# One VectorE instruction for both heads: the second masking and the leaky of a pair as 128x1024 in place of two of 128x512

## The chip, the core and the metric

The kernel runs on one core of a Trainium2 chip. The metric is the device time of one execution in microseconds (us), as the median of several runs. The profile shows one execution of its own, with the five engines (TensorE is PE for matmuls and PEld for weight loads, VectorE is DVE, ScalarE is ACT, GpSimd is POOL, SyncE is SP).

## The reference

Four graph layers follow each other over x (16 batches x 512 nodes x 64 features), with a residual and a layer norm after each. The second one, a graph attention with 8 heads, is where nearly all of the time goes, and where the change is:

```python
def gat_layer(x, graph, W, b):
    h = x @ W
    s = jnp.einsum('bnd,bmd->bnm', h, h) * graph
    s = jnp.where(s == 0.0, NEG_INF, s)
    a = jax.nn.softmax(s, axis=2)
    return jnp.einsum('bnm,bmd->bnd', a, h) + b
heads = jax.vmap(lambda W, b: gat_layer(flow_x, graph, W, b))(Wh, bh)
...
x = jax.nn.leaky_relu(cat, negative_slope=0.01)
out = gat_layer(x, graph, W_out, b_out)
```

So for 16 batches x 8 heads, and then for one output head per batch, a 512x512 score matrix is multiplied by the graph, its zeros become minus infinity, and a softmax is taken over each row. The results of the eight heads go through a leaky ReLU. The last layer is another attention, over the leaky sum of two vectors.

## The kernel before

The heads are worked off two at a time. A **pair** is two heads of one batch (kind "H", 64 pairs), the output heads of two batches ("O", 8 pairs), or the last layer of two batches ("L", 8 pairs). A pair has four **steps** t = 0 to 3, one for each block of 128 rows of the score matrix; a step works on both heads, h = 0 and 1, with a tile of 128x512 for each. The list ORDER fixes in which order the pairs come, and each engine has a loop over the steps in its own instruction stream, written out in full; engines meet by semaphores. A step g goes through the engines like this:

- PE computes the scores into banks 0 and 1 (L942, L944, L946). It waits for the maxima of the step before, since the banks are then free.
- DVE multiplies by the graph and takes the row maximum (L1312, one for each head: the tile sc and the column mx). Then it does the **second masking** (L1367, one for each head): ex = (sc == 0) - sc, with both inputs in SBUF.
- POOL makes the bias ng of the exponential from the two maxima with three small operations (pb L561, pn L562, ng L566).
- ACT takes the exponential of ex with bias ng into pr, and its row sums (L746, one for each head). It waits for ng and for the masking of its head. In its stream the copies pT_all (L712) of the step before last stand ahead of it, and the step's other copies behind it.
- PE transposes pr two steps later (L815, with the identity), ACT copies the transposed tiles (L712), and PE multiplies them with the features (L1071).

Some steps carry more. At t = 0, DVE does the **leaky** of the pair three back (L1327, one instruction for each head: hf = max(0.01 hf, hf)), between the maxima and the second masking. Once in each batch ("sides", the table SIDES), at t = 0, ACT casts the transposed x of a coming batch (L649) behind its exponentials, and DVE subtracts it (L1230) in step t = 1. Once for two batches (the table EDGE), also at t = 0, ACT makes the copies L787 and L790, and DVE follows with L1338 at t = 1. At t = 1 ACT casts the features of the next pair (L654), and DVE subtracts them at t = 2 (L1235), ahead of the masking.

Of the kernel before, what the change touches and what calls it, by code (L numbers as in the profile page):

```python
# [5 lines left out]
ALU = mybir.AluOpType  # L6
# [42 lines left out]
def kind(j):  # L49

    return ORDER[j][0] if 0 <= j < len(ORDER) and ORDER[j] else None


def index(j):

    return ORDER[j][1]


def real_step(g):

    return T * RANK[g // T] + g % T
# [82 lines left out]
def gnn_stack_program(nc, x, adj, iv, W1, b1, W2, b2, Wh, bh, Wo, bo, W_l2, W_l3, a_l3, bias_l3, out):  # L144
    with ExitStack() as ctx:
        def sb(name, shape, dt=F32):
            return ctx.enter_context(nc.sbuf_tensor(name, shape, dt))

        def sem(name):
            return ctx.enter_context(nc.semaphore(name))  # L150
# [55 lines left out]
        sc = sb("sc", [P, 4, N])  # L206
        ex = sb("ex", [P, 4, N])
# [24 lines left out]
        zz = hf  # L232
# [81 lines left out]
        h_mx = sem("h_mx")  # L314
        h_w = sem("h_w")
        h_pb = sem("h_pb")
        h_ng = sem("h_ng")
        h_E = sem("h_E")
# [10 lines left out]
        h_z = sem("h_z")  # L329
        h_lr = sem("h_lr")  # L330
# [767 lines left out]
        def _(dve):  # L1098
# [189 lines left out]
            for g in range(STEPS_ALL):  # L1288
                j, t = divmod(g, T)
                f = g % 2  # L1290
                if kind(j):
                    a = real_step(g)
                    if a >= 2:
                        dve.wait_ge(h_ng, a - 1)
                    if kind(j) == "L":
# [4 lines left out]
                        for h in range(2):  # L1300
                            dve.wait_ge(h_S, 2 * a + h + 1)
                            if a >= 2:
                                dve.wait_ge(h_E, 2 * (a - 2) + h + 1)
                            dve.scalar_tensor_tensor(out=ex[:, 2 * f + h, :], in0=ed_bc[:, h, :],  # L1304
                                                     scalar=es_col[:, q % 2, t, h:h + 1], in1=banks[h][:, :],
                                                     op0=ALU.add, op1=ALU.max).then_inc(h_w, 1)
# [7 lines left out]
                if t == 2 and kind(j - 2) == "H":  # L1314
                    i = index(j - 2)
# [6 lines left out]
                    dve.tensor_tensor(pxn[:, :], banks[4][:, :], rcbc, ALU.mult).then_inc(h_pxn, 1)  # L1322
                if t == 0 and kind(j - 3) == "H":
                    i = index(j - 3)
                    for h in range(2):
                        dve.wait_ge(h_z, 2 * i + h + 1)
                        dve.scalar_tensor_tensor(out=zz[:, h, :], in0=zz[:, h, :], scalar=0.01, in1=zz[:, h, :],  # L1327
                                                 op0=ALU.mult, op1=ALU.max).then_inc(h_lr, 1)
                if t == 2 and kind(j + 1) == "H":
                    features_low(index(j + 1))  # L1330
                if g - 1 in SIDES:
# [1 line left out]
                if g - 1 in EDGE:  # L1333
                    q = EDGE[g - 1]
                    dve.wait_ge(l_ev, 2 * q + 2)
                    if q >= 1:
                        dve.wait_ge(l_lr, 2 * q)
                    dve.scalar_tensor_tensor(out=edge_lo, in0=edge_hi.bitcast(F32), scalar=slope[:, 2:3],  # L1338
                                             in1=edge[:, q % 2, :], op0=ALU.mult, op1=ALU.add).then_inc(l_lo, 1)
# [11 lines left out]
                if t == 3 and kind(j - 2) == "O":  # L1351
                    dve.wait_ge(o_ov, OL_RANK[j - 2] + 1)
                    dve.scalar_tensor_tensor(out=z[:, :], in0=z[:, :], scalar=0.01, in1=z[:, :],
                                             op0=ALU.mult, op1=ALU.max).then_inc(o_lk, 1)
                if kind(j) == "L":
                    a = real_step(g)
# [3 lines left out]
                                                 ALU.mult, ALU.max, mx2[:, f, h:h + 1]).then_inc(h_mx, 1)  # L1360
                if kind(j) in ("H", "O"):
                    a = real_step(g)
                    for h in range(2):
                        dve.wait_ge(h_mx, 2 * a + h + 1)
                        if a >= 2:
                            dve.wait_ge(h_E, 2 * (a - 2) + h + 1)
                        dve.scalar_tensor_tensor(out=ex[:, 2 * f + h, :], in0=sc[:, 2 * f + h, :], scalar=0.0,  # L1367
                                                 in1=sc[:, 2 * f + h, :], op0=ALU.is_equal, op1=ALU.subtract)\
                           .then_inc(h_w, 1)
                if t == 0 and kind(j - 1):  # L1370
                    n = RANK[j - 1]
                    dve.wait_ge(h_E, 8 * n + 8)
# [14 lines left out]
                if g - 1 in PROP_W:  # L1387
                    q = PROP_W[g - 1]
                    dve.wait_ge(p_w_pe, q + 1)
                    for m in range(T):  # L1390
                        xs = x_two(q)[:, m, :]
                        ins = dve.scalar_tensor_tensor(out=xs, in0=banks[6][:, m * P:(m + 1) * P],
                                                       scalar=dinv[:, m:m + 1], in1=xs, op0=ALU.mult, op1=ALU.add)
# [19 lines left out]
                if 3 <= j < 3 + T and t == 3:  # L1413
                    dve.wait_ge(s_at2_hi, j - 2)
                    dve.scalar_tensor_tensor(out=AT_lo[:, j - 3, :], in0=AT[:, j - 3, :], scalar=dinv[:, j - 3:j - 2],
                                             in1=AT_hi[:, j - 3, :].bitcast(F32), op0=ALU.mult,
                                             op1=ALU.subtract).then_inc(s_at2_lo, 1)
# [27 lines left out]
```

## Time and profile before

| | us |
|---|---|
| median of 3 runs | 1467.03 (1466.84 to 1468.83) |
| the profiled execution, its own time | 1468.59 |
| its span, first to last instruction | 1466.8 |
| PE busy in the span | 1366.8 (93%) |
| DVE busy | 1169.0 (80%) |
| ACT busy | 1045.5 (71%) |
| POOL busy | 434.1 (30%) |

The mean granted clock of TensorE was 0.989 of full speed over the span. Busy time is the time in which an engine has an instruction under way; a busy share is a mean over stages, so the start (to some 180 us, the first graph layer), the long middle with its steps, and the end (from some 1300 us, where the last pairs run alone) have to be read apart.

### The profile page before, as it was taken

What the parts mean: (1) busy time and instruction counts of PE and PEld (TensorE: products, weight loads), DVE (VectorE), ACT (ScalarE), POOL (GpSimd) and SP (SyncE); (2) the same over time, 40 slices, a digit from 0 to 9 for tenths busy, and PEclk for the clock granted to TensorE, in tenths of its full rate; (3) what the DMA queues carried; (4) which work ended last, traced back from release to release, by engine and by line L of the source; (5) the groups of instructions that cost most, each with busy time, mean ns of one, the idle gap of its engine ahead of it and who ended that gap; (6) DMA issues with size and microseconds to landing.
All of it is one profiled execution on the core that took longest, in us unless ns stands there. A gap on an engine that the chain in (4) does not pass through costs nothing. (4 is left out here: it accounts for less than half of the span.)

```text
span 1466.8 us, 25755 instructions
## 1 busy us (share of the span) xinstructions
PE 1366.8 (93%) x7605; PEld 745.9 (51%) x7605; DVE 1169.0 (80%) x2615; ACT 1045.5 (71%) x2479; POOL 434.1 (30%) x1089
## 2 busy tenths in 40 slices
PE   5999989999999999999999999999999999999875
PEld 5675644445545555545454545454545554554453
DVE  3324389998898989898989898989898889987654
ACT  3212278888877888788878887888788878886533
POOL 1030034343333332333233323333234323331200
PEclk9999999999999999999999999999999999999998
DMA  8100000000000000001000100001000100010000
GB/s 151 21 1 0 0 8 23 16 23 16 16 16 23 15 23 23 9 23 30 23 9 16 38 16 16 15 23 30 8 23 9 44 9 15 16 38 15 23 8 22
DMA packets 44345, 31.29 MB, mean 21 GB/s; under 512 B 31904, under 2 KB 33440, under 8 KB 44208
## 3 DMA queue, kind: packets, MB, share of 16 engines
q1 hardware_dynamic: 42224, 28.99, 7.4%
q8 instruction: 63, 1.03, 0.3%
q10 hardware_dynamic: 1984, 0.66, 0.2%
q14 instruction: 74, 0.61, 0.1%
HBM read 27.24 MB, written 2.39 MB: 20 GB/s over the span
## 5 line engine op out<-in xcount | busy, mean ns | idle before, releaser
L746 ACT ACTIVATE pr<-ex,ng 128x512 f32<-128x512 f32 x576 | 411.8, 719 | 178.4 <-POOL ng L566 145.2
L1312 DVE CUSTOM_DVE_ANT_0 sc<-bank,A 128x512 f32<-128x512 f32 x576 | 373.3, 685 | 104.9 <-PE bank L946 87.4
L1367 DVE SCALAR_TENSOR_TENSOR ex<-sc 128x512 f32<-128x512 f32 x576 | 371.6, 686 | 0.0
L712 ACT COPY pT_all<-bank 128x512 f32<-128x512 f32 x640 | 338.8, 581 | 25.3 <-PE bank L815 25.0
L815 PE MATMUL bank<-ident,pr 128*128 128x128 f32 x2560 | 347.2, 278 | 9.6 <-ACT pT_all L712 9.5
L815 PEld LDWEIGHTS bank<-ident,pr 128*128 128x128 f32 x2560 | 275.8, 141 | 130.8 <-issue 111.6
L561 POOL TENSOR_SCALAR pb<-mx 128x2 f32<-128x2 f32 x288 | 139.7, 485 | 676.0 <-DVE mx L1312 642.9
L1071 PE MATMUL bank<-pT_all,xd 128*64 128x512 f32 x1024 | 262.1, 611 | 0.0
L942 PEld LDWEIGHTS bank<-x_st_all,hr 64*128 64x128 f32 x512 | 47.7, 183 | 221.7 <-issue 151.7
L942 PE MATMUL bank<-x_st_all,hr 64*128 64x512 f32 x512 | 127.8, 495 | 24.3 <-DVE mx L1312 24.2
L562 POOL TENSOR_SCALAR pn<-mx 128x2 f32<-128x2 f32 x288 | 144.6, 502 | 0.0
L746 ACT ACTIVATION_READ_ACCUMULATOR pr<-ex,ng 128x1 f32 x576 | 110.3, 192 | 0.0
L946 PE MATMUL bank<-x_st_all,hr 64*128 64x512 f32 x512 | 101.7, 392 | 0.0
L944 PE MATMUL bank<-x_st_all,hl 64*128 64x512 f32 x512 | 101.6, 392 | 0.0
L566 POOL TENSOR_TENSOR ng<-pb,pn 128x2 f32<-128x2 f32 x288 | 89.6, 311 | 24.0
L1071 PEld LDWEIGHTS bank<-pT_all,xd 128*64 128x64 f32 x1024 | 56.3, 135 | 79.3 <-issue 78.4
L1327 DVE SCALAR_TENSOR_TENSOR hf<-hf 128x512 f32<-128x512 f32 x128 | 82.6, 687 | 2.8 <-ACT hf L727 2.8
L727 ACT ACTIVATE hf<-bank,bh_col 128x512 f32<-128x512 f32 x128 | 81.7, 696 | 2.3 <-PE bank L955 2.3
L955 PE MATMUL bank<-z,v_st_all 64*128 64x512 f32 x256 | 70.5, 622 | 7.7 <-DVE hl L1235 7.3
L1088 PE MATMUL bank<-hf,wo_all 128*64 128x512 f32 x256 | 68.9, 616 | 3.5 <-ACT gTs L758 3.5
L746 ACT ACTIVATE pr<-sc,ng 128x512 f32<-128x512 f32 x64 | 45.8, 718 | 32.5 <-POOL ng L558 32.3
L1071 PE MATMUL bank<-pT_all,G 128*64 128x512 f32 x256 | 64.6, 610 | 0.0
(183 smaller groups left out, 1677.2 us busy)
## 6 DMA issues: line engine op xcount, KB each, us to landing
hb<-rc_rows SPq DMA_DIRECT2D x128, 128.0 KB, 2.9
ed_bc<-ed_rows SPq DMA_DIRECT2D x16, 256.0 KB, 3.4
G<-in_x_dram SPq DMA_DIRECT2D x4, 512.0 KB, 9.2
X<-in_x_dram SPq DMA_DIRECT2D x4, 512.0 KB, 6.8
out_dram<-X SPq DMA_DIRECT2D x32, 64.0 KB, 1.9
A<-in_adj_dram SPq DMA_DIRECT2D x4, 256.0 KB, 4.9
rc_rows<-rrow SPq DMA_DIRECT2D x64, 4.0 KB
v_st_all<-in_L_gnn_Wh_dram ACTq DMA_DIRECT2D x4, 128.0 KB, 5.9
```

The costliest lines, as they stand in the source:

```text
L561: pool.tensor_scalar(pb[:, f, :], mx2[:, f, :], 0.0, GROW, ALU.is_equal, ALU.mult).then_inc(h_pb, 1)
L562: pool.tensor_scalar(pn[:, f, :], mx2[:, f, :], -GROW, None, ALU.mult).then_inc(h_pb, 1)
L566: pool.tensor_tensor(ng2[:, f, :], pb[:, f, :], pn[:, f, :], ALU.add).then_inc(h_ng, 1)
L712: act.copy(pT_all[:, n % 2, h, :, tq * P:(tq + 1) * P], banks[2 + h][:, :].rearrange("p (m c) -> p m c", m=T)).then_inc(h_pt, 1)
L746: act.activation(pr[:, 2 * f + h, :], (sc if kind(j) == "L" else ex)[:, 2 * f + h, :], ACT.Exp, bias=ng2[:, f, h:h + 1], scale=GROW if kin ...
L815: return pe.transpose(to, of, ident[0:parts, 0:parts])
L942: pe.matmul(banks[h][:, :], left_hi[side[h]], right_hi[side[h], :], start=True, stop=False)
L944: pe.matmul(banks[h][:, :], left_lo[side[h]], right_hi[side[h], :], start=False, stop=False)
L946: pe.matmul(banks[h][:, :], left_hi[side[h]], right_lo[side[h], :], start=False, stop=True)\
L1071: mm = pe.matmul(banks[4][h * D:(h + 1) * D, :], val, pT_all[:, n % 2, h, m, :], start=(m == 0), stop=(m == T - 1))
L1312: dve.tensor_tensor_reduce(sc[:, 2 * f + h, :], banks[h][:, :], A[:, t, :], 1.0, LOWEST, ALU.mult, ALU.max, mx2[:, f, h:h + 1]).then_inc(h ...
L1367: dve.scalar_tensor_tensor(out=ex[:, 2 * f + h, :], in0=sc[:, 2 * f + h, :], scalar=0.0, in1=sc[:, 2 * f + h, :], op0=ALU.is_equal, op1=AL ...
```

## The change

The two instructions of the second masking in a step of an H or O pair become one over both heads, and so do the two of the leaky. Each one waits for what both had waited for, and raises its semaphore by 2 at its end, where each of the two had raised it by 1.

```diff
-                    for h in range(2):
-                        dve.wait_ge(h_z, 2 * i + h + 1)
-                        dve.scalar_tensor_tensor(out=zz[:, h, :], in0=zz[:, h, :], scalar=0.01, in1=zz[:, h, :],
-                                                 op0=ALU.mult, op1=ALU.max).then_inc(h_lr, 1)
+                    dve.wait_ge(h_z, 2 * i + 2)
+                    dve.scalar_tensor_tensor(out=zz[:, :, :], in0=zz[:, :, :], scalar=0.01, in1=zz[:, :, :],
+                                             op0=ALU.mult, op1=ALU.max).then_inc(h_lr, 2)
...
-                    for h in range(2):
-                        dve.wait_ge(h_mx, 2 * a + h + 1)
-                        if a >= 2:
-                            dve.wait_ge(h_E, 2 * (a - 2) + h + 1)
-                        dve.scalar_tensor_tensor(out=ex[:, 2 * f + h, :], in0=sc[:, 2 * f + h, :], scalar=0.0,
-                                                 in1=sc[:, 2 * f + h, :], op0=ALU.is_equal, op1=ALU.subtract)\
-                           .then_inc(h_w, 1)
+                    dve.wait_ge(h_mx, 2 * a + 2)
+                    if a >= 2:
+                        dve.wait_ge(h_E, 2 * (a - 2) + 2)
+                    both = slice(2 * f, 2 * f + 2)
+                    dve.scalar_tensor_tensor(out=ex[:, both, :], in0=sc[:, both, :], scalar=0.0, in1=sc[:, both, :],
+                                             op0=ALU.is_equal, op1=ALU.subtract).then_inc(h_w, 2)
```

The place of the instructions in DVE's stream stays, and the streams of PE, ACT, POOL and SP don't change in the loop. DVE's stream before, at a step t = 0 and the two after it, in a batch's "sides" (ISA is the masking with maximum and the reading of its result, hf is the tile of the leaky, ex of the second masking):

```order
L1312 ISA mx 128x1
L1327 SCALAR_TENSOR_TENSOR hf<-hf 128x512 x2
L1367 SCALAR_TENSOR_TENSOR ex<-sc 128x512 x2
L1375 RECIPROCAL h_rc<-h_ls 128x8
L1312 ISA sc,mx<-bank,A 128x512
L1312 ISA mx 128x1
L1312 ISA sc,mx<-bank,A 128x512
L1312 ISA mx 128x1
L1230 TENSOR_TENSOR x_st_all<-bank,x_st_all 128x512
L1367 SCALAR_TENSOR_TENSOR ex<-sc 128x512 x2
L1267 TENSOR_REDUCE st_ssq<-G 128x8
```

The same place now:

```order
L1312 ISA mx 128x1
L1326 SCALAR_TENSOR_TENSOR hf<-hf 128x1024
L1366 SCALAR_TENSOR_TENSOR ex<-sc 128x1024
L1373 RECIPROCAL h_rc<-h_ls 128x8
L1312 ISA sc,mx<-bank,A 128x512
L1312 ISA mx 128x1
L1312 ISA sc,mx<-bank,A 128x512
L1312 ISA mx 128x1
L1230 TENSOR_TENSOR x_st_all<-bank,x_st_all 128x512
L1366 SCALAR_TENSOR_TENSOR ex<-sc 128x1024
L1267 TENSOR_REDUCE st_ssq<-G 128x8
```

At t = 0 four instructions in a row with both inputs in SBUF have become two; what stands before and behind them is the same.

## Rows read from the trace of the kernel before

**Rows 1.** Busy time of each engine in the middle, 200 to 1300 us, and the granted clock.

```profile
core 0: us, PE busy (x) PEld busy (x) DVE busy (x) ACT busy (x) POOL busy (x), PEclk, DMA share, GB/s
200.00:1300.00 1100.00, 1058.83 (x6231) 553.34 (x6230) 986.16 (x2251) 898.05 (x2169) 382.08 (x955) 1.00 0.07 20
```

**Rows 2.** What PE waited for, 200 to 1300 us: total us, times, longest.

```profile
PE bank L942 <- DVE mx L1312: 20.8, 25, 1.3
...
PE bank L1088 <- ACT gTs L758: 3.5, 3, 1.5
...
PE bank L815 <- ACT pT_all L712: 2.4, 7, 0.7
PE bank L902 <- DVE x_st_all L1230: 1.6, 1, 1.6
```

**Rows 3.** DVE instructions by line and shape, count | busy us, mean ns | idle before.

```profile
L1367 DVE SCALAR_TENSOR_TENSOR ex<-sc 128x512 f32<-128x512 f32 x576 | 371.6, 686 | 0.0
...
L1171 DVE TENSOR_TENSOR X<-X,rstd 128x1024 f32<-128x1024 f32 x2 | 2.5, 1225 | 0.1
```

**Rows 4.** What DVE waited for, 200 to 1300 us: total us, times, longest.

```profile
DVE sc L1312 <- PE bank L946: 82.1, 98, 2.8
...
DVE x_st_all L1230 <- ACT x_st_all L649: 4.1, 13, 0.6
```

**Rows 5.** Timeline at a batch's sides: start us, us, engine, line, [idle before].

```profile
706.43 1.29 DVE L1327 SCALAR_TENSOR_TENSOR hf<-hf 128x512 f32<-128x512 f32 x2
706.61 0.60 POOL L561 TENSOR_SCALAR pb<-mx 128x2 f32<-128x2 f32 x1 [2.26 <-DVE mx L1312]
...
707.17 0.64 POOL L562 TENSOR_SCALAR pn<-mx 128x2 f32<-128x2 f32 x1
707.64 1.29 DVE L1367 SCALAR_TENSOR_TENSOR ex<-sc 128x512 f32<-128x512 f32 x2
...
707.89 0.49 POOL L566 TENSOR_TENSOR ng<-pb,pn 128x2 f32<-128x2 f32 x1
...
708.50 0.72 ACT L746 ACTIVATE pr<-ex,ng 128x512 f32<-128x512 f32 x1 [1.46 <-POOL ng L566]
...
709.92 0.56 ACT L649 CAST x_st_all<-bank 128x512 fp32r<-128x512 f32 x1
...
710.50 0.23 POOL L562 TENSOR_SCALAR pn<-mx 128x2 f32<-128x2 f32 x1
710.52 0.69 DVE L1230 TENSOR_TENSOR x_st_all<-bank,x_st_all 128x512 fp32r<-128x512 f32 x1 [0.29 <-ACT x_st_all L649]
...
710.81 0.20 POOL L566 TENSOR_TENSOR ng<-pb,pn 128x2 f32<-128x2 f32 x1
...
714.28 0.50 PE L942 MATMUL bank<-x_st_all,hr 64*128 64x512 f32 x2 [0.50 <-DVE mx L1312]
```

**Rows 6.** What ACT waited for, 200 to 1300 us: total us, times, longest.

```profile
ACT pr L746 <- issue: 32.2, 45, 1.5
```

**Rows 7.** Timeline at an EDGE step and the two behind it.

```profile
678.95 0.58 ACT L790 CAST AT<-bank 128x512 fp32r<-128x512 f32 x1
...
679.66 0.75 DVE L1338 SCALAR_TENSOR_TENSOR AT<-AT,slope 128x512 f32<-128x512 f32 x1
...
681.70 0.72 ACT L746 ACTIVATE pr<-ex,ng 128x512 f32<-128x512 f32 x1 [1.19 <-POOL ng L566]
...
683.72 0.69 DVE L1235 TENSOR_TENSOR hl<-bank,hr 128x512 fp32r<-128x512 f32 x1 [0.57 <-ACT hr L654]
...
684.33 1.28 DVE L1367 SCALAR_TENSOR_TENSOR ex<-sc 128x512 f32<-128x512 f32 x2
...
685.24 0.72 ACT L746 ACTIVATE pr<-ex,ng 128x512 f32<-128x512 f32 x1
...
688.08 1.04 ACT L712 COPY pT_all<-bank 128x512 f32<-128x512 f32 x2
...
688.78 1.11 PE L815 MATMUL bank<-ident,pr 128*128 128x128 f32 x8 [0.28 <-ACT pT_all L712]
```


## The prediction, made before the changed kernel ran

> **What bounds the kernel now.** I read the busy times of the middle first. In the 1100 us from 200 to 1300 us PE is busy for 1058.8 us, at the full granted clock, DVE for 986.2 and ACT for 898.1 [rows 1]. So PE is the bound, and at most 41 us can be had there by feeding it better. DVE is the next one, not the first.
>
> The waits say the same from the other side. DVE waits for PE's scores 98 times, 82.1 us in all [rows 4]: whatever DVE saves ahead of such a wait only makes the wait longer. PE waits for a maximum of DVE 25 times, 20.8 us in all; for a copy of ACT that frees the transpose's bank 7 times (2.4 us); for a copy of ACT ahead of L1088 3 times (3.5 us); and once for L1230 [rows 2]. These few places decide what this change is worth. I followed them back in the timeline. Of the 13 times that DVE's L1230 waits for ACT's cast L649 [rows 4], DVE doesn't wait again before PE waits for DVE: 12 times at L942, as at 714.28 us [rows 5], and once at L902 [rows 2]. The other 13 of the 25 start from a wait of DVE for PE.
>
> **What the change takes from DVE.** Two instructions of 128x512 take 1.29 us from the start of the first to the end of the second [rows 5], one takes 0.686 [rows 3]. So the second starts 0.604 after the first, and the next instruction 1.208 after it. The trace has no 128x1024 of this operation; the nearest row is the 128x1024 tensor-tensor on SBUF, 1.225 us [rows 3]. With the same overlap of 0.08 at its end, the next instruction starts 1.143 after it. The saving is 0.065 us for each of 288 maskings (576 instructions, [rows 3]) and 64 leakys, 22.9 us of DVE's time in all. From below the saving is 0 (a wide one costs as much as the two), from above 0.15 (the whole of what a 128x512 takes beyond the 0.539 that the second 512 columns cost). I take 0.065.
>
> The Trainium skill, "VectorE: DVE Perf Modes", section on the errata of SBUF sources, says that the fixed latency is paid once for each instruction, and gives 58 cycles of it at 0.96 GHz. An estimate by that page is 0.060 us an instruction, 21 us in all. By the page's rule alone, with DVE as what paces the kernel, the time would fall by all of that; what speaks against this is PE's busy time, above.
>
> Of the 22.9 us the path gets little. Each of the 13 waits of PE at L942 that start from a wait of DVE for PE has one masking in its chain: 13 x 0.065 = 0.8 us.
>
> **What the change does to POOL.** This is where it costs. Look at the step t = 0 in the timeline [rows 5]. POOL's first small operation (L561) starts 0.18 us after the leaky, takes 0.60 and ends at 707.21, 0.09 after the first leaky half ends (706.43 + 0.686 = 707.12). The second (L562) ends at 707.81, 0.09 after the second half (707.72). The third (L566) ends at 708.38, just behind the first half of the masking (708.33). The same operations one step later, beside a DVE that is idle or reads PSUM, take 0.23 and 0.20 (710.50 and 710.81), and L566 ends 0.28 after L562. So each POOL operation waits out the DVE instruction with two SBUF inputs that runs when it comes, and gets its turn at the boundary. The change halves the number of boundaries. Worked out for this step: the wide leaky runs from 706.43 to 707.66, L561 ends at 707.74; the wide masking has started at 707.57 and runs to 708.80, so L562 ends at 708.89; L566 finds the way free and ends 0.28 later, at 709.17. Before it was 708.38: ng comes 0.79 us later at each t = 0 with a leaky. The exponential at 708.50 waited for ng (idle 1.46), so it comes 0.79 later too. At an ordinary step without leaky L561 is 0.54 later, but L562 no longer waits (0.23 for 0.64): 0.1 later.
>
> That a wide instruction keeps POOL out for its whole length is read from narrow ones, so the bounds are 0 (POOL slips in within it) and 0.79. The Trainium skill, "SBUF — State Buffer", section "Who interferes with whom", says that a VectorE instruction with two SBUF inputs and a GpSimd one that reads SBUF exclude each other for the whole instruction; by this page the upper bound holds. The rows above show it for the narrow ones, with 0.60 for 0.23.
>
> **What it does to the exponential.** Both heads' maskings now end at 1.225 instead of the first at 0.686: where the exponential waits for the masking and not for ng, it is 0.54 later. That is 45 times in the middle (waits put down to no engine, [rows 6]), mostly at t = 2, where L1235 stands ahead of the masking and ng is ready early.
>
> **Where lateness reaches PE.** PE transposes a step's pr two steps later, and in most places that leaves over 1 us; there both delays are hidden by the exponential's lead, and if that cover were gone each would cost its 0.5 to 0.8. Three kinds of places have none:
> - *Sides.* ACT's cast L649 stands behind the late exponentials, so it comes 0.79 later; DVE's L1230 already waits for it (0.29) and comes 0.79 later; behind it stand one masking (0.065 less), the maxima, and PE's L942, which already waits. 0.79 - 0.065 = 0.72 each, 13 times: 9.4 us.
> - *EDGE.* L790 ends at 679.53, L1338 starts at 679.66 [rows 7]. With L790 0.79 later, and 0.05 from its end to the start of L1338 as between L649 and L1230 [rows 5], L1338 starts at 680.37, 0.71 later. The masking starts behind it at 681.03 and ends at 682.25, the exponential starts some 0.1 after that, 0.65 later than at 681.70. L1235 waits for the cast behind it (0.57) and comes 0.65 later; the next masking starts at 684.98 and ends at 686.21, its exponential starts at 686.3 instead of 685.24: 1.06 later. ACT has no gap from there to the copies at 688.08, for which PE waits at 688.78. EDGE comes six times before 1300 us, and six of the 7 waits for that copy [rows 2] are these: 6 x 1.06 = 6.4 us.
> - *L1088.* PE waits 3 times for the copy gTs [rows 2], which stands behind the exponential of t = 1. There the masking's end counts: 3 x 0.54 = 1.6 us.
>
> The start and the end, where PE also waits at a few steps, I take as nothing: the same small delays and savings, well under 1 us each way.
>
> **Sum.** 9.4 + 6.4 + 1.6 - 0.8 = 16.6 us slower. The profiled execution took 1468.59, so the like of it would take 1485.2; it lay 1.56 above the median of 1467.03, so the median goes to 1483.6. I say 1483.
>
> **The rivals.**
> - *The delays are absorbed.* POOL and ACT have time (382 and 898 of 1100 us busy, [rows 1]), and if POOL's turn comes early enough, or a stall at one place shortens the next, only a few of the 22 places cost. Against it: each of the chains starts from a wait that is there already. With the sides at a quarter (2.3) and the rest at nothing, less 0.8: 1468.5, no change that can be measured.
> - *Faster: DVE paces more of the loop than I give it, and POOL slips in.* If POOL is not kept out longer by the wide instruction, the costs at the sides and at EDGE fall away, and the 25 waits at L942 each lose what DVE saved since its last restart, one to three instructions: 25 x 0.065 to 0.2, or 1.6 to 5 us. Time 1462 to 1465.4. It decides where L561 beside a wide instruction still takes 0.6 us. All of PE's waits for DVE gone would be the end of it. The extreme, by the rule on the fixed latency, is 22.9 us less, 1444; PE's 41 us of idle time leave room for it in sum, but not at those places.
> - *Slower still.* The 45 late exponentials and the t = 0 ones meet more than the 22 places, since ACT's stream gets tighter at every pair. If the sides' delay carries the next masking's exponential (0.79 + 0.54) through to PE, 13 x 0.54 = 7 more: 1490.
> - *The wide instruction costs 1.29, no saving.* The sum rises by 0.8 + 13 x 0.065 and by 0.13 at each late ng: about 4 more, 1487.
>
> **How the numbers follow.** The forecast case, with its costs at between a half and a full of each term, gets 0.62 (1475 to 1487). Slower still, the costlier wide one with it, 0.14. Absorbed 0.16. Faster 0.08, of which the extreme 0.02. No change means within 0.2% (2.9 us), about what a measurement of this kernel can tell. The range leaves out the far faster and the far slower ends: 1466 to 1489; the likeliest case's own is 1475 to 1487. Slower 0.76, same 0.16, faster 0.08.
>
> **What would show it.** In the changed profile: L1366 near 1225 ns, next DVE instruction 1.14 after it; L561 at about 1.13 us where it took 0.60, L562 at about 1.2 at t = 0 and 0.23 elsewhere; ACT's wait for ng up; L1230's wait for L649 from 0.3 to 1.1 each, PE's wait at L942 behind it up by 0.7; PE's waits for pT_all near 9 us. DVE busy falls by about 23 us while the span grows. The prediction is wrong if L561 stays at 0.6, if L649 isn't later against the leaky before it, or if PE's waits at these 22 places don't grow.

## The result, and the profile after

| | before | after |
|---|---|---|
| median of 4 runs each, us | 1467.93 (1466.84 to 1469.27) | 1495.43 (1492.60 to 1498.75) |
| profiled execution, us | 1468.59 | 1498.75 |
| its span, us | 1466.8 | 1496.9 |
| mean granted clock | 0.989 | 0.982 |

The ratio is 1.0188 with a 95% interval of 1.0171 to 1.0205: 27.5 us slower. The forecast was 1483, with a range that ended at 1489, so the sign was right and the size was not.

The first page of the profile, busy times over the span:

```profile
PE 1382.7 (92%) x7605; PEld 750.8 (50%) x7605; DVE 1158.8 (77%) x2263; ACT 1046.5 (70%) x2479; POOL 523.0 (35%) x1089
```

POOL's busy time grew by 89 us with the same 1089 instructions, so its operations got longer. DVE's fell by 10.2 us, where the prediction said 23. The groups by line and shape (count | busy us, mean ns | idle before), of DVE and then of POOL, answer to [rows 3]:

```profile
L1366 DVE SCALAR_TENSOR_TENSOR ex<-sc 128x1024 f32<-128x1024 f32 x288 | 352.6, 1224 | 11.8 <-issue 0.5
L1326 DVE SCALAR_TENSOR_TENSOR hf<-hf 128x1024 f32<-128x1024 f32 x64 | 78.2, 1222 | 7.0 <-ACT hf L727 6.9
```

```profile
L561 POOL TENSOR_SCALAR pb<-mx 128x2 f32<-128x2 f32 x288 | 241.4, 838 | 621.5 <-DVE mx L1312 580.6 <-ACT pr L746 40.2
```

The wide masking takes 1.224 us, as forecast. What [rows 3] don't have is the idle time ahead of it: 11.8 us, where it was 0.0. L561 takes 0.838 us in the mean; before, it took 139.7 us in all, 0.485 each.

What the engines waited for from 200 to 1330 us (total us, times, longest), PE first, then DVE, then ACT. They answer to [rows 2, 4, 6], whose window is 30 us shorter. Two rows of the kernel before over this same window stand last:

```profile
PE bank L942 <- DVE mx L1312: 20.4, 25, 1.5
PE bank L815 <- ACT pT_all L712: 10.0, 14, 1.2
...
PE bank L1088 <- ACT gTs L758: 5.0, 3, 1.9
PE bank L815 <- DVE x_st_all L1230: 4.1, 10, 0.6
```

```profile
DVE x_st_all L1230 <- ACT x_st_all L649: 12.8, 13, 1.1
DVE hl L1235 <- ACT hr L654: 10.7, 19, 1.1
DVE sc L1312 <- POOL ng L566: 9.8, 17, 0.6
```

```profile
ACT pr L746 <- POOL ng L566: 123.9, 110, 2.3
ACT pr L746 <- issue: 68.7, 82, 2.1
```

```profile
PE bank L942 <- DVE mx L1312: 21.4, 26, 1.3
ACT pr L746 <- POOL ng L566: 134.5, 132, 2.1
```

L1230's wait went from 0.3 to 1.0 us each. PE's wait for the copy pT_all went from 2.4 to 10.0 us, and a new wait is there, PE's transposes behind L1230 (4.1 us, 10 times), which no step of the prediction had. PE's three waits at L1088 grew by 0.5 us each. The exponential waits for the masking (named "issue") 82 times, 68.7 us in all; before it was 45 times and 32.2 us [rows 6]. Its wait for ng, which the prediction said would go up, fell from 134.5 us (132 times) to 123.9 (110 times): at many steps the masking, and not POOL, is now what comes last. DVE's maxima wait 17 times for the late ng, one more wait that no step named. And PE's wait at L942 did not grow, though the prediction said "up 0.7": PE loses the time ahead of it.

A batch's sides, the timeline (start us, us, engine, line, [idle before]) that answers to [rows 5]:

```profile
721.81 1.22 DVE L1326 SCALAR_TENSOR_TENSOR hf<-hf 128x1024 f32<-128x1024 f32 x1
...
721.98 1.14 POOL L561 TENSOR_SCALAR pb<-mx 128x2 f32<-128x2 f32 x1 [2.08 <-ACT pr L746]
...
722.95 1.22 DVE L1366 SCALAR_TENSOR_TENSOR ex<-sc 128x1024 f32<-128x1024 f32 x1
723.08 1.17 POOL L562 TENSOR_SCALAR pn<-mx 128x2 f32<-128x2 f32 x1
...
724.33 0.20 POOL L566 TENSOR_TENSOR ng<-pb,pn 128x2 f32<-128x2 f32 x1
724.56 0.72 ACT L746 ACTIVATE pr<-ex,ng 128x512 f32<-128x512 f32 x1 [1.67 <-POOL ng L566]
...
725.99 0.56 ACT L649 CAST x_st_all<-bank 128x512 fp32r<-128x512 f32 x1
...
726.59 0.69 DVE L1230 TENSOR_TENSOR x_st_all<-bank,x_st_all 128x512 fp32r<-128x512 f32 x1 [1.03 <-ACT x_st_all L649]
...
727.42 0.27 PE L815 MATMUL bank<-ident,h_rc 128*8 128x128 f32 x1 [0.40 <-DVE x_st_all L1230]
...
728.49 0.72 ACT L746 ACTIVATE pr<-ex,ng 128x512 f32<-128x512 f32 x1 [0.45 <-issue]
...
730.28 0.50 PE L942 MATMUL bank<-x_st_all,hr 64*128 64x512 f32 x2 [0.46 <-DVE mx L1312]
...
736.75 1.94 PE L1071 MATMUL bank<-pT_all,xd 128*64 128x512 f32 x8
```

Read each row as its distance from the leaky. L561 takes 1.14 us for 0.60. L649 starts 4.18 us behind the leaky (before 3.49, so 0.69 later), L1230 4.78 (4.09), L942 8.47 (7.85, so 0.62 later), and PE's L1071 two steps on 14.94. Before, this L1071 stood at 720.41, 13.98 behind its leaky: one side costs 0.96 us, 0.62 up to L942 and 0.34 behind it. L942's own wait is 0.46, near the 0.50 of before, since PE has already stood 0.40 us at the transpose behind L1230, in the same chain.

### The profile page after: what moved, and what is told of

The parts are those of the page before. It is cut to its first block and busy times, and to the rows that moved or that the text cites. A ratio compares the mean times of both kernels' runs of the same rounds, so it can differ in the third digit from the quotient of the medians.

```text
span 1496.9 us, 25183 instructions
## 1 busy us (share of the span) xinstructions
PE 1382.7 (92%) x7605; PEld 750.8 (50%) x7605; DVE 1158.8 (77%) x2263; ACT 1046.5 (70%) x2479; POOL 523.0 (35%) x1089
## 5 line engine op out<-in xcount | busy, mean ns | idle before, releaser
L561 POOL TENSOR_SCALAR pb<-mx 128x2 f32<-128x2 f32 x288 | 241.4, 838 | 621.5 <-DVE mx L1312 580.6
L815 PE MATMUL bank<-ident,pr 128*128 128x128 f32 x2560 | 351.5, 280 | 17.7 <-ACT pT_all L712 17.3
L1366 DVE SCALAR_TENSOR_TENSOR ex<-sc 128x1024 f32<-128x1024 f32 x288 | 352.6, 1224 | 11.8 <-issue 0.5
L815 PEld LDWEIGHTS bank<-ident,pr 128*128 128x128 f32 x2560 | 277.3, 142 | 145.0 <-issue 133.8
L1071 PE MATMUL bank<-pT_all,xd 128*64 128x512 f32 x1024 | 263.1, 613 | 0.0
L942 PEld LDWEIGHTS bank<-x_st_all,hr 64*128 64x128 f32 x512 | 47.8, 183 | 222.2 <-issue 152.6
L942 PE MATMUL bank<-x_st_all,hr 64*128 64x512 f32 x512 | 127.8, 495 | 24.0 <-DVE mx L1312 23.8
L562 POOL TENSOR_SCALAR pn<-mx 128x2 f32<-128x2 f32 x288 | 127.3, 442 | 0.0
L1071 PEld LDWEIGHTS bank<-pT_all,xd 128*64 128x64 f32 x1024 | 56.5, 136 | 79.8 <-issue 78.4
L566 POOL TENSOR_TENSOR ng<-pb,pn 128x2 f32<-128x2 f32 x288 | 83.0, 288 | 24.0
L1326 DVE SCALAR_TENSOR_TENSOR hf<-hf 128x1024 f32<-128x1024 f32 x64 | 78.2, 1222 | 7.0 <-ACT hf L727 6.9
L955 PE MATMUL bank<-z,v_st_all 64*128 64x512 f32 x256 | 72.8, 641 | 8.1 <-DVE hl L1235 7.9
L1088 PE MATMUL bank<-hf,wo_all 128*64 128x512 f32 x256 | 68.9, 616 | 5.0 <-ACT gTs L758 5.0
L1071 PE MATMUL bank<-pT_all,G 128*64 128x512 f32 x256 | 64.6, 610 | 0.0
```

Source lines behind the costliest of these rows:

```text
L561: pool.tensor_scalar(pb[:, f, :], mx2[:, f, :], 0.0, GROW, ALU.is_equal, ALU.mult).then_inc(h_pb, 1)
L562: pool.tensor_scalar(pn[:, f, :], mx2[:, f, :], -GROW, None, ALU.mult).then_inc(h_pb, 1)
L566: pool.tensor_tensor(ng2[:, f, :], pb[:, f, :], pn[:, f, :], ALU.add).then_inc(h_ng, 1)
L815: return pe.transpose(to, of, ident[0:parts, 0:parts])
L942: pe.matmul(banks[h][:, :], left_hi[side[h]], right_hi[side[h], :], start=True, stop=False)
L1071: mm = pe.matmul(banks[4][h * D:(h + 1) * D, :], val, pT_all[:, n % 2, h, m, :], start=(m == 0), stop=(m == T - 1))
```

## The experiments

All ratios are against the kernel before, run in turn with it on the same chip; a median comes from 4 runs unless said otherwise.

**One half of the change each.** First the masking alone is wide: in the changed kernel, the leaky goes back to two instructions. The second kernel is the converse, with the leaky wide and the masking as before.

```diff
-                    dve.wait_ge(h_z, 2 * i + 2)
-                    dve.scalar_tensor_tensor(out=zz[:, :, :], in0=zz[:, :, :], scalar=0.01, in1=zz[:, :, :],
-                                             op0=ALU.mult, op1=ALU.max).then_inc(h_lr, 2)
+                    for h in range(2):
+                        dve.wait_ge(h_z, 2 * i + h + 1)
+                        dve.scalar_tensor_tensor(out=zz[:, h, :], in0=zz[:, h, :], scalar=0.01, in1=zz[:, h, :],
+                                                 op0=ALU.mult, op1=ALU.max).then_inc(h_lr, 1)
```

> Only the second masking is one instruction of 128x1024; the leaky stays two. First theory, POOL's turns: at t = 0 the first two bias operations still find the boundaries behind the two leaky halves, but the third finds the wide masking just started, and ng is 0.54 us late instead of 0.79. The signal of the masking is as late as in the changed kernel. So most of the 27.5 us stay: 18 to 25 us over the kernel before (ratio 1.012 to 1.017), L561's median still near 0.6 at t = 0 and 1.14 elsewhere. Rival, the wide leaky is what costs: under 8 us (ratio below 1.006).

> Only the leaky is one instruction of 128x1024; the masking stays two, each with its own signal. First theory, POOL's turns: at t = 0 ng is some 0.5 us late, at all other steps nothing changes, and the exponential's signals are as before. The sides cost 0.5 to 0.8 us each, 13 times, and EDGE little, since L1338 is late but the halves' signals are early: 6 to 11 us over the kernel before (ratio 1.004 to 1.008). Rival, the late signal of the second head's masking is all of it: no change (ratio 0.999 to 1.001).

Masking alone: 1491.40 us, ratio 1.0159 (1.0144 to 1.0174). Leaky alone: 1474.49, ratio 1.0040 (1.0025 to 1.0056). Most comes from the masking, and the two excesses add up to 0.0199, about the whole. The kernel with the wide leaky alone is the one that shows POOL's turn by itself, since its maskings are narrow and each raises its own signal:

```profile
709.16 1.22 DVE L1326 SCALAR_TENSOR_TENSOR hf<-hf 128x1024 f32<-128x1024 f32 x1
...
711.67 0.72 ACT L746 ACTIVATE pr<-ex,ng 128x512 f32<-128x512 f32 x1 [1.92 <-POOL ng L566]
```

From the leaky to the exponential it is 2.51 us here, for 2.07 before [rows 5]: 0.44 later by POOL alone.

**Two narrow instructions, but one signal at the end.** Of both pairs, the second instruction alone raises the semaphore, by 2. (For the leaky this delays nobody: PE, the only one to wait for it, waits for both halves in the kernel before too. So what follows is the masking's signal.) The POOL operations find the same boundaries as before. Once with the waits merged ahead of the first instruction, as the change has them:

```diff
-                    for h in range(2):
-                        dve.wait_ge(h_mx, 2 * a + h + 1)
-                        if a >= 2:
-                            dve.wait_ge(h_E, 2 * (a - 2) + h + 1)
-                        dve.scalar_tensor_tensor(...).then_inc(h_w, 1)
+                    dve.wait_ge(h_mx, 2 * a + 2)
+                    if a >= 2:
+                        dve.wait_ge(h_E, 2 * (a - 2) + 2)
+                    for h in range(2):
+                        ins = dve.scalar_tensor_tensor(...)
+                    ins.then_inc(h_w, 2)
```

> The instructions are those of the kernel before, two of 128x512 each, with the order and the boundaries for POOL unchanged; only the first of two no longer signals, and the second raises the semaphore by 2. First theory, POOL's turns: the bias is as early as before, and only exponentials that wait for the masking come 0.6 us later: at EDGE, 6 times up to 0.5, at L1088 up to 0.5 each, 2 to 7 us over the kernel before (ratio 1.001 to 1.005). Rival, the late signal for the first head is what costs, and POOL's lateness is hidden: 20 us or more (ratio over 1.013).

Measured: 1495.18 us, ratio 1.0182 (1.0165 to 1.0199). That is the whole slowdown, with narrow instructions and with L561 at a mean of 0.520 us. So POOL's turns are not needed for it: as the main cause they fall here. The two parts of this edit were then run apart. The late signal alone, each half with its own waits:

```diff
                     for h in range(2):
                         dve.wait_ge(h_mx, 2 * a + h + 1)
                         if a >= 2:
                             dve.wait_ge(h_E, 2 * (a - 2) + h + 1)
-                        dve.scalar_tensor_tensor(...).then_inc(h_w, 1)
+                        ins = dve.scalar_tensor_tensor(...)
+                    ins.then_inc(h_w, 2)
```

> The kernel before with its two narrow instructions and each one's own wait; only the first no longer signals and the second raises the semaphore by 2. Second theory, the signal: what the change costs is that the first head's exponential hears of its masking only when the second half is done, 0.6 us later, and that alone is nearly all of the 27 us: 20 to 27 us over the kernel before (ratio 1.014 to 1.018). Rival, the wait: a masking that stands right behind the maxima now waits for the second maximum to be read out, 0.1 to 0.2 us at a step, which DVE doesn't have; then this kernel, without that wait, is under 8 us over (ratio below 1.006).

And the merged waits alone, with a signal at the end of each half:

```diff
-                    for h in range(2):
-                        dve.wait_ge(h_mx, 2 * a + h + 1)
-                        if a >= 2:
-                            dve.wait_ge(h_E, 2 * (a - 2) + h + 1)
+                    dve.wait_ge(h_mx, 2 * a + 2)
+                    if a >= 2:
+                        dve.wait_ge(h_E, 2 * (a - 2) + 2)
+                    for h in range(2):
                         dve.scalar_tensor_tensor(...).then_inc(h_w, 1)
```

> The kernel before, two narrow instructions with a signal each, but the first one waits for what both had waited for (both maxima, both exponentials of two steps ago, both halves of the ACT result). Second theory, the signal: nothing to speak of, 0 to 4 us (ratio 1.000 to 1.003). Rival, the wait: 15 us or more (ratio over 1.010), with idle time of DVE ahead of the masking.

Late signal: 1491.40 us, ratio 1.0153 (1.0136 to 1.0170). Merged waits: 1476.74, ratio 1.0056 (1.0041 to 1.0071), more than the 4 us at most that were expected of them. The late signal by itself brings four fifths of the slowdown. The late signal's timeline at the sides, the same place as above (same columns):

```profile
715.82 1.29 DVE L1327 SCALAR_TENSOR_TENSOR hf<-hf 128x512 f32<-128x512 f32 x2
...
715.99 0.60 POOL L561 TENSOR_SCALAR pb<-mx 128x2 f32<-128x2 f32 x1 [2.27 <-DVE mx L1312]
...
717.03 1.29 DVE L1368 SCALAR_TENSOR_TENSOR ex<-sc 128x512 f32<-128x512 f32 x2
...
717.28 0.49 POOL L566 TENSOR_TENSOR ng<-pb,pn 128x2 f32<-128x2 f32 x1
...
718.49 0.72 ACT L746 ACTIVATE pr<-ex,ng 128x512 f32<-128x512 f32 x1 [1.46 <-DVE h_rc L1376]
...
719.91 0.56 ACT L649 CAST x_st_all<-bank 128x512 fp32r<-128x512 f32 x1
...
724.27 0.50 PE L942 MATMUL bank<-x_st_all,hr 64*128 64x512 f32 x2 [0.52 <-DVE mx L1312]
```

The bias ng ends at 717.77 here, as early as before, yet the exponential starts at 718.49: the second half of the masking ends at 718.32, and only then comes the signal. (The wait is put down to L1376; the instruction that the exponential needs is L1368.) From the leaky to the exponential it is 2.67 us; before it was 2.07 [rows 5], in the changed kernel 2.75. So two delays run side by side, the signal's and POOL's, and the later one decides. Either alone is enough to delay the exponential (0.60 by the signal, 0.44 by POOL); together they make 0.68, so POOL's adds 0.08 to what the signal costs already.

What merged waits do stands in DVE's own timeline. First the kernel before, between the second maximum and the masking, then the merged waits, then the changed kernel:

```profile
717.16 0.08 DVE L1312 DVE_READ_ACCUMULATOR2_ANT mx<- 128x1 f32 x1
717.16 0.69 DVE L1367 SCALAR_TENSOR_TENSOR ex<-sc 128x512 f32<-128x512 f32 x1
```

```profile
721.13 0.08 DVE L1312 DVE_READ_ACCUMULATOR2_ANT mx<- 128x1 f32 x1
721.25 0.69 DVE L1367 SCALAR_TENSOR_TENSOR ex<-sc 128x512 f32<-128x512 f32 x1
```

```profile
733.09 0.08 DVE L1312 DVE_READ_ACCUMULATOR2_ANT mx<- 128x1 f32 x1
733.27 1.23 DVE L1366 SCALAR_TENSOR_TENSOR ex<-sc 128x1024 f32<-128x1024 f32 x1
```

Before, the masking of the first half waits for the first maximum, long read, and starts together with the reading of the second. Now it needs the second one too, so it starts 0.12 us later with narrow instructions and 0.18 later when wide. That loses more than the 0.065 that the wide form saves, wherever the masking stands right behind the maxima. In sum the merged waits alone raised DVE's busy time from 1169.0 to 1180.6 us, since the reading no longer lies inside the masking, and its idle time ahead of the masking from 0.0 to 4.3.

**POOL's part by itself.** One POOL operation makes the bias in place of three, in the changed kernel and in the kernel before. Both leave out the replacement of a row maximum of zero.

```diff
-                        pool.tensor_scalar(pb[:, f, :], mx2[:, f, :], 0.0, GROW, ALU.is_equal, ALU.mult).then_inc(h_pb, 1)
-                        pool.tensor_scalar(pn[:, f, :], mx2[:, f, :], -GROW, None, ALU.mult).then_inc(h_pb, 1)
-                        pool.wait_ge(h_pb, biased)
                         if a >= 2:
                             pool.wait_ge(h_E, 2 * (a - 2) + 2)
-                        pool.tensor_tensor(ng2[:, f, :], pb[:, f, :], pn[:, f, :], ALU.add).then_inc(h_ng, 1)
+                        pool.tensor_scalar(ng2[:, f, :], mx2[:, f, :], -GROW, None, ALU.mult).then_inc(h_ng, 1)
```

> The changed kernel with one POOL operation for the bias instead of three; it leaves out the replacement of a maximum that is zero. POOL then needs one boundary, ng comes at t = 0 1.4 us earlier than in the changed kernel and long before the masking's end at all steps. First theory, POOL's turns: the cost is gone, 0 to 5 us over the kernel before or below it (ratio under 1.004). Second theory, the signal: only the 0.2 us at t = 0 by which ng came behind the masking's signal goes, 3 to 6 us of the 27: 20 to 25 us over the kernel before (ratio 1.013 to 1.017).

> The kernel before with the short bias of the eighth run (one POOL operation; it leaves out the replacement of a maximum that is zero). It is what the eighth run has to be held against. Second theory, the signal: with the bias out of the way in both, the wide instructions still cost nearly what they cost, 18 to 25 us between this and the eighth run, so this one lies at 1461 to 1468 (ratio 0.995 to 1.000). First theory, POOL's turns: the difference between the two shrinks to under 8 us, which this kernel could only show by being slower than 1478 (ratio over 1.007).

Wide: 1486.39 us, ratio 1.0119 (1.0101 to 1.0137). Before with the same: 1462.35, ratio 0.9956 (0.9939 to 0.9972). With POOL's chain this short the change still costs 24.0 us (1486.39 - 1462.35) of the 27.5. That leaves some 3.5 us to POOL's turns, or 0.0025 between the ratios (1.0188 less 1.0119 less what 0.9956 lies below 1), where each ratio is known to 0.0017: it isn't clear of nothing. The wide one came out just under the 1.013 that was expected.

**The casts ahead of the exponentials.** In ACT's stream at a sides or EDGE step, L649, L787 and L790 go ahead of the step's exponentials, in the changed kernel and in the one before:

```diff
+                if g in SIDES:
+                    side_high(SIDES[g])
+                if g in EDGE:
+                    q = EDGE[g]
...
+                    act.copy(edge[:, q % 2, :], banks[6][:, :]).then_inc(l_ev, 1)
...
+                    act.copy(edge_hi, banks[6][:, :]).then_inc(l_ev, 1)
                 if kind(j):
                     a = real_step(g)
                     n = RANK[j]
                     act.wait_ge(h_ng, a + 1)
...
-                if g in SIDES:
-                    side_high(SIDES[g])
...
-                if g in EDGE:
-                    q = EDGE[g]
```

> The changed kernel, with ACT's cast of the sides (L649) and its two copies of EDGE (L787, L790) put ahead of the exponentials of their step instead of behind them, so that DVE's L1230 and L1338 no longer hang on the late bias. First theory, the cost sits where DVE waits for these copies: the sides (some 1.15 us each by the difference of the two traces, 13 times) and EDGE (0.93, 6 times) go, some 20 us of the 27.5, and the sides gain beyond that since L1230's old wait goes too: 0 to 9 us over the kernel before (ratio 1.000 to 1.006), L1230's wait for L649 gone. Rival, ACT's stream is late at every pair and the stalls only move elsewhere: still 15 us or more over (ratio over 1.010).

> The kernel before, with ACT's cast of the sides and its two copies of EDGE ahead of the exponentials of their step, as in the fourth run. If the sides and EDGE are where DVE, and behind it PE, hang on a late exponential, the kernel before gains too: L1230's waits for L649 (0.3 us each, 13 times) and most of the 0.5 to 1.1 us that PE waits at L942 behind them go, 3 to 7 us less than before (ratio 0.995 to 0.998). Rival, those waits of PE are set by DVE's own work and not by the cast: no change (ratio 0.999 to 1.001).

Changed kernel with it: 1476.37 us, ratio 1.0053 (1.0038 to 1.0068), so 8.5 us are left of the 27.5. The kernel before with it: 1463.29 (5 runs), ratio 0.9965 (0.9951 to 0.9979). **This one beats both kernels.** Its sides, same columns:

```profile
703.66 1.29 DVE L1327 SCALAR_TENSOR_TENSOR hf<-hf 128x512 f32<-128x512 f32 x2
...
704.13 0.62 ACT L649 CAST x_st_all<-bank 128x512 fp32r<-128x512 f32 x1
...
707.36 0.69 DVE L1230 TENSOR_TENSOR x_st_all<-bank,x_st_all 128x512 fp32r<-128x512 f32 x1
...
711.12 0.50 PE L942 MATMUL bank<-x_st_all,hr 64*128 64x512 f32 x2
```

L649 starts 0.47 us behind the leaky, where ACT had waited for ng, in place of 3.49. L1230 and L942 have no wait ahead of them, and L942 comes 7.46 us behind the leaky for 7.85: 0.39 less, 13 times, 5.1 us, against 5.0 measured. The copies of EDGE, moved by the same edit, brought nothing that shows: the steps behind them are as long as before. On this order of ACT's stream the change still costs 13.1 us (1476.37 - 1463.29). By the lag of PE's transposes (the table below is made by it), the two profiles differ by 3.9 us at EDGE, 3.9 at the sides, 4.8 over ordinary steps and 1.6 at one drop of the clock, less 0.8 at the start and the end. So a cast moved ahead takes most of the sides' cost away, and doesn't make the merge pay.

**The leaky behind the masking.** On top of that kernel the leaky goes behind masking and reciprocal, so that the masking is not held back by it:

```diff
-                if t == 0 and kind(j - 3) == "H":
-                    i = index(j - 3)
-                    for h in range(2):
-                        dve.wait_ge(h_z, 2 * i + h + 1)
...
+                if t == 0 and kind(j - 3) == "H":
+                    i = index(j - 3)
+                    for h in range(2):
+                        dve.wait_ge(h_z, 2 * i + h + 1)
...
                 if t == 1 and kind(j - 3) in ("O", "L"):
```

> The seventh run's kernel (narrow instructions, ACT's casts ahead), with the leaky of t = 0 behind the masking and the reciprocal instead of ahead of the masking. The masking's signal comes 1.2 us earlier at t = 0 and the bias's third operation can find the way free: the exponential of t = 0 starts 0.3 to 0.5 us earlier. If that lateness still reached PE somewhere after the casts had been moved, 1 to 3 us less than the seventh run (ratio 0.994 to 0.996 to the kernel before); if it is hidden there by now, the same as the seventh run (0.996 to 0.997); if the maxima behind the leaky are pushed out, slower than it.

1463.82 us (10 runs), ratio 0.9965 (0.9956 to 0.9974): no different from the kernel without this step. An earlier masking at t = 0 buys nothing there.

## Why the prediction was right and where it was wrong

**Which step failed.** The sum did, in four terms. The sides were put at 0.72 us each and cost 0.97. The steps outside sides and EDGE were put at 0.8 us in all (1.6 for L1088, less the saving) and cost 4.0. Places where TensorE's clock drops and the start and end were put at nothing, and cost 7.6 and 1.4 in the profiled execution. And the cause that the prediction gave for the sides, POOL's turns alone, is not what decides there: the late signal brings their whole cost by itself.

**What bounds the kernel: right in the main.** The sides and EDGE, 17.2 us by the table below, are places where PE waits along a chain that starts with a late exponential. The rest isn't all of this kind.

**The wide instruction's own price: right; DVE's saving: wrong.** 1.224 us was measured for the forecast 1.225, and the next instruction 1.14 behind (721.81 to 722.95). The Trainium skill, "VectorE: DVE Perf Modes", section on the errata of SBUF sources, has a fixed latency of 58 cycles paid once per instruction; the trace agrees, with 0.065 us saved for each pair. The 22.9 us of saving did not come, though. DVE's busy time fell by 10.2 us and its idle time before the masking rose by 11.8. The saving of "0.065 us for each of 288 maskings" took the merged waits as free. They cost 11.6 us of busy time by the kernel that has them alone (so 23 less 11.6 is near the 10.2 measured), and the idle time ate the rest.

**POOL's turns: the mechanism right, the place in the sum wrong.** "L561 at about 1.13 us where it took 0.60" was measured as 1.14, L562 as 1.17. At this step ng ends 2.72 us behind the start of the leaky, for 1.95 before: 0.77 later, against 0.79. The Trainium skill, "SBUF — State Buffer", section "Who interferes with whom", has the exclusion last for the whole instruction; by that rule the trace agrees, since L561 starts 0.17 us behind the start of the wide leaky and ends 0.09 behind its end. But the sum gave the sides to POOL alone and used the signal's 0.54 only elsewhere. At the sides the signal alone brings the exponential 0.60 later, and the kernel with the late signal shows it. The two are parallel, and with both wide POOL's is the larger by under 0.1. That the forecast 0.79 for L649 lay near the measured 0.69 is in part luck, since 0.60 comes without POOL.

**The sides: the term was mis-sized.** 0.72 us each was forecast. The row of L649 came 0.69 later for 0.79, and L942 0.62 later for 0.72. What was left out stands behind L942: 0.34 more at the side shown, 0.96 in all. At t = 1 the exponential waits for the wide masking again (0.45, "issue"), and ACT's copies behind it hold up PE's next transposes and L1071. This is read from the timeline and was not tried by itself. The rival "slower still" had this mechanism, with 0.54 each. To see what each kind of place cost, I took the start of PE's transposes of each of the 320 steps in both profiles and summed by how much the lag between them grew. The span grew by 30.2 us:

| | measured, us | forecast |
|---|---|---|
| 12 sides without a drop of the clock | 11.7 (0.97 each) | 0.72 each |
| 6 EDGE places | 5.5 (0.92 each) | 1.06 each |
| 4 places where the clock dropped, a side's own cost among them | 7.6 | nothing |
| other steps, L1088 among them (3 x 0.52) | 4.0 | 1.6 - 0.8 |
| start and end | 1.4 | nothing |

The same sums for the kernels with one part each, against the kernel before (us, one profile each; places with a drop of the clock, the start and the end left out), say which part costs where:

| | sides | EDGE | other steps |
|---|---|---|---|
| late signal alone | 11.9 | 5.8 | 0.4 |
| merged waits alone | -0.6 | 0.0 | 4.0 |
| wide leaky alone (POOL's turn) | 3.4 | -1.5 | -0.1 |

So the sides and EDGE are the late signal's, and the ordinary steps, where the prediction saw a small gain, are the merged waits'.

**EDGE: right in kind, a little less in size.** The places of [rows 7], as they are now:

```profile
689.30 1.22 DVE L1326 SCALAR_TENSOR_TENSOR hf<-hf 128x1024 f32<-128x1024 f32 x1
...
693.95 0.58 ACT L790 CAST AT<-bank 128x512 fp32r<-128x512 f32 x1
...
694.56 0.75 DVE L1337 SCALAR_TENSOR_TENSOR AT<-AT,slope 128x512 f32<-128x512 f32 x1 [0.52 <-ACT AT L790]
...
695.23 1.22 DVE L1366 SCALAR_TENSOR_TENSOR ex<-sc 128x1024 f32<-128x1024 f32 x1
...
696.53 0.72 ACT L746 ACTIVATE pr<-ex,ng 128x512 f32<-128x512 f32 x1 [1.03 <-issue]
...
698.55 0.69 DVE L1235 TENSOR_TENSOR hl<-bank,hr 128x512 fp32r<-128x512 f32 x1 [0.89 <-ACT hr L654]
...
703.30 1.04 ACT L712 COPY pT_all<-bank 128x512 f32<-128x512 f32 x2
```

L1337 waits 0.52 for L790, as the chain of the prediction had it, the exponential and L1235 follow, and the copy for which PE waits starts 14.00 us behind the leaky. Before, the leaky started at 675.00 and the copy at 688.08 [rows 7], so 13.08: 0.92 later for 1.06. The transposes behind it wait 1.20 us for 0.28.

**The clock: left out.** TensorE's granted clock fell in the middle of the changed kernel four times, to 0.5, its lower level of 1.2 GHz, for most of a stretch of 4 us each (a mean of 0.57 to 0.58); in the profile of the kernel before it never did there. The windows around the four (us, then busy times, then PEclk, DMA share and GB/s):

```profile
221.00:225.00 4.00, 4.00 (x16) 1.81 (x13) 3.13 (x6) 2.99 (x8) 1.84 (x4) 0.58 0.20 68
299.00:303.00 4.00, 4.00 (x17) 2.29 (x18) 2.76 (x7) 1.54 (x5) 1.32 (x2) 0.57 0.21 66
429.00:433.00 4.00, 3.61 (x10) 1.32 (x12) 1.98 (x3) 3.00 (x8) 0.00 (x0) 0.57 0.00 0
794.00:798.00 4.00, 4.00 (x14) 2.07 (x16) 3.91 (x7) 2.86 (x8) 1.70 (x3) 0.57 0.23 66
```

The kernel with merged waits alone shows such a place clearly (its timeline, PE):

```profile
780.25 0.50 PE L942 MATMUL bank<-x_st_all,hr 64*128 64x512 f32 x2 [1.26 <-DVE mx L1312]
...
781.55 1.95 PE L955 MATMUL bank<-z,v_st_all 64*128 64x512 f32 x4 [0.33 <-DVE hl L1235]
...
783.43 1.91 PE L815 MATMUL bank<-ident,pr 128*128 128x128 f32 x8
```

PE waits 1.26 and then 0.33 us, and behind that L955 takes 1.95 us and L815 1.91, where both else take 1.02 and 1.09: 1.75 us lost at one place. In the changed kernel four such places make 6 to 7 us, an estimate from this one, and most of the 7.6 in the table. Counted from 190 to 1380 us, one profile each, there were none in the kernel before and none with the casts ahead of its exponentials, 1 with the wide masking alone, 2 with the late signal, 3 with one signal and merged waits, 4 with the wide leaky alone, and 5 with merged waits alone; in that execution (1478.62 us) the steps with a drop grew by 8.3 us and the others between 190 and 1380 us by 3.3. Waits as long as these stand in the kernel before too ([rows 2] has one of 1.6 us ahead of L902), and its other runs had a mean granted clock of 0.984 to 0.991, so they are not free of drops either. Which waits bring one is open, and was not tried by itself.

How much of the 27.5 us between the medians is the clock's is open too. The profiled execution of the changed kernel has the lowest clock of its four (0.982, the others 0.985 to 0.987) and is the slowest, 3.3 us above the median. But the drops don't explain the miss by themselves: without them the table still adds up to 22.6 us for the forecast 16.6, and the wide masking alone, with one drop in its profile, cost 1.59%.

**The rivals.** "Absorbed" and "faster" fell: the delays reached PE at all three kinds of places that the prediction named. "Slower still", 1490, came nearest to 1495.43, and the stated range ended below it. "The wide instruction costs 1.29" fell with 1.224. Added one behind the other, the late signal brings 0.0153 (23.2 us, drops of the clock included), the merged waits on top of it 0.0029 (1.0182 less 1.0153), and the wide instructions with POOL's longer turns on top of both 0.0006, which the intervals can't tell from nothing. The parts overlap: late signal and merged waits alone would give 1.0209 together, and gave 1.0182; and taking POOL's chain away gave 3.5 us, no more than the intervals allow for.

## What to carry to other kernels

Two instructions in one is also one signal in place of two: before counting the fixed latency saved, look at who is released by the first half, and price its delay by the rest of the wide instruction. If that consumer's engine has other work behind it that somebody waits for, move that work ahead, into the wait; here it gave 0.35% on the kernel as it was, where the merge lost 1.9%. And a merged instruction inherits the latest of the waits, even the reading of an accumulator that the first half never needed.

## What the runs showed of the hardware

- A DVE instruction that needs the maximum read just ahead of it starts 0.12 us (128x512) or 0.18 us (128x1024) behind the start of that reading; one that doesn't need it starts with it, at 0.00.
- A POOL operation of two elements per partition takes 1.14 us beside a 128x1024 DVE instruction with two SBUF inputs, 0.60 beside two of 128x512, and 0.23 beside neither.
- TensorE's granted clock fell to its lower level (means of 0.57 to 0.58 over 4 us) four times in the middle of the changed kernel; one such place, in the kernel with merged waits, cost 1.75 us. The profiles of kernels that differ by waits of some 0.1 us had 0 to 5 such places, and runs of one and the same kernel differ in their mean clock as well (0.984 to 0.991).
